# An order of stages for each engine, and its companions, in a two-phase recurrent-attention and expert kernel

## The chip, the cores and the metric

The kernel runs on one core of a Trainium2 chip. The metric is the device time of one execution in microseconds (us); lower is better. The kernel before takes 3317.39 us, the median of 3 runs (3314.16 to 3319.42).

## The reference, cut to what matters

```python
xn = layernorm(x)                                  # x: 4 x 2048 x 512, float32, 8192 tokens
# attention branch
mixed = silu(causal_conv4(xn @ W_qkv.T))           # depthwise, 4 taps; then q, k, v: 16 heads of 32
z = xn @ W_z.T
beta = sigmoid(xn @ W_b.T); g = -exp(A_log) * softplus(xn @ W_a.T + dt_bias)
q, k = l2norm(q) / sqrt(32), l2norm(k)
S = S * exp(g_t) + outer(k_t, v_t * b_t)           # one 32 x 32 state for each head
o_t = q_t @ S
s = (rmsnorm(o) * silu(z)) @ W_out.T
# expert branch: 8 experts, top 1, capacity 1024 tokens each
probs = softmax(xn @ W_sw + b_sw); factor = pmax / pmax
xs = xn * factor
final = where(keep, gelu(xs @ W1[e] + b1[e]) @ W2[e] + b2[e], xs)   # an unkept token gives xs itself
out = x + s * silu(final)
```

A token whose expert has been given 1024 earlier tokens is not kept: its row is x + s * silu(xs).

## The kernel before, in words

**Phase A** (`phase_a`, lines up to 1041) makes the attention branch, the routing and xs. The 8192 tokens are 32 groups of 256, and each group has two chunks of 128 tokens. A step works on group n, whose q, k and v are there, and beside it makes q, k and v of group n+1. The work is cut into named stages ("kT", "sc", "U", "PV", "inter", "unit", ...). One list, `STAGES`, is written out by hand, and all five engines walk through this same list; each does its own part of each stage and waits on semaphores for the others. `FRONT`, `FIRST`, `LAST` and `TAIL` are parts of that list for the ends of the loop. The names that matter below, with the lines of the profile:

- "unit" 0 to 5 (L464 to L466): TensorE makes 256 channels of q, k or v as 24 matmuls of 256 columns, each number split in two parts of fp32r (hi and lo), with three products. "z" 0 and 1 do the same for z. They take turns in the two PSUM banks pj0 and pj1. "out" (L464 to L466, bank_vt) is the output projection.
- "pre" (L664, L669, L670): ScalarE copies a unit out of PSUM to `pre` and writes the last tap of the convolution to its destination. GpSimd puts three halo columns in front (L1028) and saves the last three (L1033). "conv" (L903): VectorE adds the other three taps, two instructions for each, six for a unit. "silu" (L679) finishes it.
- "kT", "vT", "xT": transposes on TensorE. "gates" (L561): 16 matmuls of 80 columns, with the tokens as the loaded weights and the gate weights as what moves; then a chain of small VectorE operations (L803 to L820). "route" ranks the tokens within their experts, "factor" makes xs on GpSimd (L1007) and scatters the token numbers (L1019).
- "sc", "U", "PV" (L513, L524, L533): products within a chunk; "Sscan" (L768) carries the states; "inter" (L542): q times the states. For "inter" four DMAs a chunk spread q into `qdbd`, where each head has a block of its own and the other 96 rows are zero, so that all 128 rows of the array are used:

```python
mm = pe.matmul(bank["o"][h * HD:(h + 1) * HD, t * P + s * HD:t * P + (s + 1) * HD], qdbd[:, t, h, s * SUB:(s + 1) * SUB],
               S5[c][:, t * HD:(t + 1) * HD, s], start=False, stop=(t == QT - 1 and s == NS - 1), skip_group_check=True)
```

- "rms", "og", "oHi", "oLo": the norm of o, its transpose and its split for "out". In `TAIL`, GpSimd also gathers the first expert's rows at the place of "rms" (L988).
- "xr", "fd", "ob", "ob_out": for every token, kept or not, phase A makes the row x + s * silu(xs) (L688, L996, L999) and stores it to the output; phase B writes over the kept rows.

**Phase B** (`phase_b`) starts after a barrier of all engines (L154). Each of 8 experts has two passes (u) of 512 tokens, and a pass 16 steps f. In a step TensorE does "layer1" of f+1 (L1220, 12 matmuls of 512 columns) and then "layer2" of f (L1233, 12 matmuls). ScalarE does Gelu (L1287) and casts the hi parts (L1289, L1265, L1269); VectorE makes the lo parts (L1329, L1320, L1324). After a pass VectorE adds b2 (L1363). In steps 1 and 2 of the next pass ScalarE puts Silu on two tiles each (`gate`, L1274), GpSimd multiplies, adds and scatters each of the four tiles (`finish_rows`, L1154, L1156, L1190), then the SP queue loads new token numbers (L1145), GpSimd gathers the rows of the pass after (L1168, `xg`), and TensorE transposes them from step 8 on (`turn`, L1208).

## Time and profile before

| | |
|---|---|
| median of 3 runs | 3317.39 us |
| the profiled execution | 3321.89 us |
| its span, first to last instruction | 3319.8 us |
| TensorE busy | 3024.4 us (91%) |
| VectorE busy | 2195.3 us (66%) |
| ScalarE busy | 1879.1 us (57%) |
| GpSimd busy | 1155.3 us (35%) |
| mean granted TensorE clock | 0.956 |

The shares are means over two phases with different limits, so they have to be read by stretches of time. A busy TensorE is not one at its peak, since the profile overlaps its matmuls. PEclk is the clock that was granted, 1.0 for 2.4 GHz and 0.5 for 1.2 GHz.

### The profile page before, as it was taken

The page shows a single profiled execution, that of the slowest core. Times are in us where ns is not written, and L with a number is a line of the kernel's source. Part 1 is how long each engine was busy: PE and PEld are TensorE (multiplying, and loading weights), DVE is VectorE, ACT ScalarE, POOL GpSimd, SP SyncE. Part 2 cuts the span into 40 slices and gives each one's busy share as a digit, 9 for nine tenths or more (in the row PEclk, how much of TensorE's full clock was granted, in tenths as well). Part 3 has the DMA queues.
Part 4 walks back from the last instruction along what each step waited for, and adds up shares of the span by engine and source line. Part 5 has one row for each costly group of instructions (what it writes and reads, how often), then busy time and mean ns, then how long its engine had stood idle before and what let it go on. Part 6 is the DMA issues. An engine that isn't in the chain of part 4 may idle for free. (4 is left out here: it accounts for less than half of the span.)

```text
span 3319.8 us, 80346 instructions
## 1 busy us (share of the span) xinstructions
PE 3024.4 (91%) x29205; PEld 2609.2 (79%) x29205; DVE 2195.3 (66%) x4658; ACT 1879.1 (57%) x3160; POOL 1155.3 (35%) x1370
## 2 busy tenths in 40 slices
PE   6989898989899888988896799999999999999997
PEld 5878787878788788878785688888788887878886
DVE  5888888888898889888885344444444444444444
ACT  4656656666665666666664355555455555555553
POOL 2343434343443434343434232232233333322232
PEclk9989999999999999999997899999999999999999
DMA  2333324332324242323333422141412122221311
GB/s 86 99 103 94 114 82 110 86 114 82 114 82 120 81 118 82 113 86 110 90 99 94 146 80 89 39 152 44 149 33 96 47 98 67 92 82 40 133 45 48
DMA packets 233307, 302.09 MB, mean 91 GB/s; under 512 B 43641, under 2 KB 126201, under 8 KB 232945
## 3 DMA queue, kind: packets, MB, share of 16 engines
q1 hardware_dynamic: 210416, 243.63, 24.0%
q0 software_dynamic: 22528, 53.31, 5.0%
q8 instruction: 266, 4.36, 0.7%
q14 instruction: 97, 0.79, 0.1%
HBM read 192.11 MB, written 68.22 MB: 78 GB/s over the span
## 5 line engine op out<-in xcount | busy, mean ns | idle before, releaser
L464 PE MATMUL bank_pj<-xT_hi,wT_hi 128*128 128x256 f32 x2048 | 638.7, 312 | 82.3 <-issue 40.7
L1329 DVE TENSOR_TENSOR hid_lo<-hid,hid_hi 128x512 fp32r<-128x512 f32 x256 | 202.8, 792 | 624.5 <-ACT hid_hi L1289 624.5
L465 PE MATMUL bank_pj<-xT_lo,wT_hi 128*128 128x256 f32 x2048 | 609.0, 297 | 0.0
L466 PE MATMUL bank_pj<-xT_hi,wT_lo 128*128 128x256 f32 x2048 | 608.2, 297 | 0.0
L464 PEld LDWEIGHTS bank_pj<-xT_hi,wT_hi 128*128 128x128 f32 x2048 | 421.1, 206 | 124.5 <-issue 77.9
L465 PEld LDWEIGHTS bank_pj<-xT_lo,wT_hi 128*128 128x128 f32 x2048 | 422.6, 206 | 0.7
L466 PEld LDWEIGHTS bank_pj<-xT_hi,wT_lo 128*128 128x128 f32 x2048 | 420.5, 205 | 0.0
L903 DVE SCALAR_TENSOR_TENSOR kv<-pre,cw,kv 128x256 f32<-128x256 f32 x768 | 355.9, 511 | 9.2
L1154 POOL TENSOR_TENSOR s_rows<-s_rows,y 128x512 f32<-128x512 f32 x60 | 77.7, 1295 | 782.6 <-ACT y L1274 781.2
L1324 DVE TENSOR_TENSOR w_lo<-w_raw,w_hi 128x512 fp32r<-128x512 f32 x256 | 214.7, 839 | 137.2 <-ACT w_hi L1269 137.2
L1033 POOL COPY halo<-pre 128x6 f32<-128x6 f32 x192 | 74.8, 390 | 590.0 <-ACT pre L664 577.8
L1269 ACT CAST w_hi<-w_raw 128x512 fp32r<-128x512 f32 x256 | 159.3, 622 | 207.7 <-PE bank_sc L1233 207.7
L1287 ACT ACTIVATE hid<-bank_kv,b_e 128x512 f32<-128x512 f32 x128 | 88.3, 690 | 247.5 <-PE bank_kv L1220 247.3
L1320 DVE TENSOR_TENSOR w_lo<-w_raw,w_hi 128x512 fp32r<-128x512 f32 x256 | 214.4, 838 | 7.0 <-ACT w_hi L1265 7.0
L1233 PE MATMUL bank_pj<-w_hi,hid_hi 128*128 128x512 f32 x512 | 200.4, 391 | 12.8 <-DVE hid_lo L1329 12.8
L1287 ACT ACTIVATE hid<-bank_o,b_e 128x512 f32<-128x512 f32 x128 | 88.3, 690 | 216.7 <-PE bank_o L1220 216.5
L1220 PE MATMUL bank_kv<-bxT_hi,w_hi 128*128 128x512 f32 x512 | 204.3, 399 | 7.1 <-issue 7.1
L1220 PE MATMUL bank_o<-bxT_hi,w_hi 128*128 128x512 f32 x512 | 202.9, 396 | 1.5 <-DVE bxT_lo L1316 1.5
L664 ACT COPY pre<-bank_pj 128x512 f32<-128x512 f32 x192 | 112.3, 585 | 161.1 <-PE bank_pj L466 110.7
L1220 PE MATMUL bank_kv<-bxT_lo,w_hi 128*128 128x512 f32 x512 | 201.2, 393 | 0.0
L1220 PE MATMUL bank_kv<-bxT_hi,w_lo 128*128 128x512 f32 x512 | 201.2, 393 | 0.0
L1220 PE MATMUL bank_o<-bxT_hi,w_lo 128*128 128x512 f32 x512 | 200.1, 391 | 0.0
(239 smaller groups left out, 7977.7 us busy)
## 6 DMA issues: line engine op xcount, KB each, us to landing
...
qbd<-qc SPq DMA_DIRECT2D x256, 64.0 KB
EB<-e_tab SPq DMA_DIRECT2D x256, 64.0 KB, 2.2
cumbc<-cum_tab SPq DMA_DIRECT2D x128, 128.0 KB, 2.8
...
vbd<-v_tm SPq DMA_DIRECT2D x256, 64.0 KB, 2.0
qdbd<-cumbc SPq DMA_DIRECT2D x256, 64.0 KB, 2.1
```

The source lines that it names most:

```text
L464: pe.matmul(dst, ah, bh, start=i == 0, stop=False)
L465: pe.matmul(dst, ah, bl, start=False, stop=False)
L466: mm = pe.matmul(dst, al, bh, start=False, stop=i == len(pairs) - 1)
L664: act.copy(pre[c % 2][:, :, 3:3 + GT], bank[b][:, :].rearrange("p (j t) -> p j t", j=2)).then_inc(pre_ready, 1)
L903: dve.scalar_tensor_tensor(y[:, j, :], pre[c % 2][:, j, k:k + GT], cw[:, 2 * c + j, k:k + 1], y[:, j, :], ALU.mult, ALU.add).then_inc(conv ...
L1220: mm = pe.matmul(hbank[i][:, :], w[i][:, c, :], xt[a][:, c, :], start=(n == 0), stop=(n == 3 * KC - 1))
L1233: mm = pe.matmul(ybank[t][:, :], h[i][:, tk], w[i][:, :], start=(f == 0 and n == 0), stop=(f == FT - 1 and n == 2))
L1269: act.copy(w2_hi[f % 2][:, :], w2_raw[:, f, :]).then_inc(w2_hi_ready, 1)
L1287: act.activation(hid[i][:, :], hbank[i][:, :], ACT.Gelu, bias=b1_e[:, f:f + 1], scale=GELU_R).then_inc(hid_ready, 1)
L1320: dve.tensor_tensor(w1_lo[f % 2][:, :, :], w1_raw[:, :, f * P:(f + 1) * P], w1_hi[f % 2][:, :, :].bitcast(F32), ALU.subtract).then_inc(w1_ ...
L1324: dve.tensor_tensor(w2_lo[f % 2][:, :], w2_raw[:, f, :], w2_hi[f % 2][:, :].bitcast(F32), ALU.subtract).then_inc(w2_lo_ready, 1)
L1329: dve.tensor_tensor(hid_lo[f % 2][:, :], hid[f % 2][:, :], hid_hi[f % 2][:, :].bitcast(F32), ALU.subtract).then_inc(hid_lo_ready, 1)
```

## The change

The one list becomes five, one for each engine. Beside that:

- "gates" loads the gate weights into the array and moves the tokens (8 matmuls of 256 columns); ScalarE copies the result to `gw`, and a new stage "logits" turns it back with two small matmuls, which also add the hi and lo parts. The chain of small VectorE operations follows "logits". "route" adds its counts on TensorE with the running sum in `seen` (two small GpSimd additions), and VectorE has five small operations fewer in both stages together.
- "tap": the first tap of the convolution is made by ScalarE (two instructions a unit) and added by GpSimd; VectorE's "conv" has four instructions a unit in place of six. There are six `pre` buffers, so the halo comes from the buffer's own end and is not saved apart.
- "inter" takes the 32 rows of its head from `qd` and from the state. `qdbd` and its eight DMAs a group go.
- "xr", "fd", "ob" and "ob_out" go from phase A. Phase A stores instead a table of the unkept tokens (`drop_tab`, stages "slots" and "drop_out"). Phase B makes the rows x + s * silu(xs), four tiles of 128 tokens in each pass, in steps 2 to 14, and scatters only the unkept ones.
- In phase B silu(a) is computed as a/2 * (1 + tanh(a/2)): ScalarE does Tanh in place of Silu, and VectorE multiplies (`weigh`) before GpSimd may start.

The diff, cut to its core:

```diff
-STAGES = [
-    ("eb", 1), ("rms", "prev"), ("xr", "prev"), ("z", 0), ("qd", 0), ("stats", 0), ("xn", 0), ("D", 0), ("kT", 0), ("z", 1), ("og", "prev"),
-    ("xT", 0), ("k_sum", 0), ("qbd", 1), ("vbd", 0), ("kw", 0), ("norms", 0), ("oHi", "prev"), ("silu_z", 0), ("P", 0), ("vscale", 0), ("qdbd", 0),
-    ("oLo", "prev"), ("cd", 0), ("sc", 0), ("vT", 0), ("vp", 0), ("silu_z", 1), ("gates", 0), ("s_out", "prev"), ("D", 1), ("qdbd", 1), ("unit", 0),
-    ("out", "prev"), ("U", 0), ("vbd", 1), ("e_out", 0), ("softplus", 0), ("unit", 1), ("pre", 0), ("Sscan", 0), ("pre", 1), ("xr", 0), ("conv", 0),
-    ("kT", 1), ("norms", 1), ("PV", 0), ("unit", 2), ("silu", 0), ("vT", 1), ("k_sum", 1), ("conv", 1), ("qbd", "next"), ("inter", 0),
...
+ORDER = {
+    "PE": [
+        ("kT", 0), ("z", 0), ("z", 1), ("xT", 0), ("sc", 0), ("vT", 0), ("gates", 0), ("unit", 0), ("logits", 0), ("out", "prev"), ("route", 0),
+        ("unit", 1), ("kT", 1), ("U", 0), ("unit", 2), ("PV", 0), ("vT", 1), ("inter", 0), ("unit", 3), ("decays", 0), ("sc", 1), ("unit", 4),
+        ("U", 1), ("unit", 5), ("PV", 1), ("out", 0), ("inter", 1),
+    ],
+    "ACT": [
+        ("kT", 0), ("rms", "prev"), ("stats", 0), ("xn", 0), ("norms", 0), ("xT", 0), ("silu_z", 0), ("gates", 0), ("silu_z", 1), ("oHi", "prev"),
+        ("pre", 0), ("tap", 0), ("logits", 0), ("pre", 1), ("kT", 1), ("softplus", 0), ("U", 0), ("out", "prev"), ("norms", 1), ("tap", 1),
+        ("osq", 0), ("pre", 2), ("tap", 2), ("rms", 0), ("silu", 0), ("pre", 3), ("silu", 1), ("tap", 3), ("decays", 0), ("oHi", 0), ("U", 1),
+        ("pre", 4), ("squares", 0), ("silu", 2), ("tap", 4), ("silu", 3), ("pre", 5), ("tap", 5), ("out", 0), ("osq", 1), ("silu", 4), ("silu", 5),
+    ],
+    "DVE": [
+        ("rms", "prev"), ("stats", 0), ("xn", 0), ("k_sum", 0), ("og", "prev"), ("xT", 0), ("vscale", 0), ("D", 0), ("vp", 0), ("oLo", "prev"),
+        ("kw", 0), ("P", 0), ("logits", 0), ("D", 1), ("softplus", 0), ("route", 0), ("k_sum", 1), ("Sscan", 0), ("kw", 1), ("vscale", 1),
+        ("e_split", 0), ("conv", 0), ("factor", 0), ("vp", 1), ("rms", 0), ("conv", 1), ("og", 0), ("conv", 2), ("cumT", 0), ("P", 1), ("oLo", 0),
+        ("conv", 3), ("Sscan", 1), ("squares", 0), ("conv", 4), ("conv", 5),
+    ],
+    "POOL": [
+        ("halo", 0), ("halo", 1), ("halo", 2), ("qd", 0), ("og", "prev"), ("halo", 3), ("rms", "prev"), ("tap", 0), ("cd", 0), ("cd", 1),
+        ("halo", 4), ("tap", 1), ("slots", 0), ("tap", 2), ("route", 0), ("og", 0), ("tap", 3), ("factor", 0), ("halo", 5), ("tap", 4), ("tap", 5),
+    ],
...
                 elif kind == "inter":
-                    pe.wait_ge(qdbd_loaded, 64 * (g.chunk(c) + 1))
+                    pe.wait_ge(qd_ready, g.n + 1)
...
-                                mm = pe.matmul(bank["o"][h * HD:(h + 1) * HD, t * P + s * HD:t * P + (s + 1) * HD], qdbd[:, t, h, s * SUB:(s + 1) * SUB],
-                                               S5[c][:, t * HD:(t + 1) * HD, s], start=False, stop=(t == QT - 1 and s == NS - 1), skip_group_check=True)
+                                mm = pe.matmul(bank["o"][h * HD:(h + 1) * HD, t * P + s * HD:t * P + (s + 1) * HD], qd[h * HD:(h + 1) * HD, t, c * P + s * SUB:c * P + (s + 1) * SUB],
+                                               S5[c][h * HD:(h + 1) * HD, t * HD:(t + 1) * HD, s], start=False, stop=(t == QT - 1 and s == NS - 1), skip_group_check=True)
...
+                elif kind == "tap":
+                    U = NU * (g.n + 1) + c
+                    act.wait_ge(pre_ready, U + 1)
+                    after(act, first_tap_ready, U)
+                    for j in range(2):
+                        op = act.activation(tap0[:, j, :], pre[c][:, j, 0:GT], ACT.Copy, scale=cw[:, 2 * c + j, 0:1])
+                    op.then_inc(tap_ready, 1)
...
+                elif kind == "tap":
+                    pool.wait_ge(tap_ready, NU * (g.n + 1) + c + 1)
+                    y = unit_channels(nxt, c)
+                    pool.tensor_tensor(y, y, tap0[:, :, :], ALU.add).then_inc(first_tap_ready, 1)
...
+        def base_rows(u, a):
+            after(sp, base_scattered, 16 * ST * u)
+            sp.dma_start(drop[a][:, :, :], row(drop_u, u)).then_inc(drop_loaded, 16)
+            for t in range(ST):
+                for dst, src in ((base_x, x_i), (base_s, s_i), (base_f, xs_i)):
+                    sp.dma_start(dst[:, t, :], row(src, ST * u + t)).then_inc(base_loaded[t], 16)
...
     def finish_rows(eng, i, t):
-        eng.wait_ge(y_gated, i + 1)
+        eng.wait_ge(y_weighed, i + 1)
...
         def gate(u, tiles):
-                act.activation(y[:, t, :], y[:, t, :], ACT.Silu).then_inc(y_gated, 1)
+                act.activation(th[:, t, :], y[:, t, :], ACT.Tanh).then_inc(y_gated, 1)
...
+                    if f in BASE_AT:
+                        gate_base(u, [BASE_AT.index(f)])
...
+                    if f in (2, 3) and not (isinstance(u, int) and u == 0):
+                        for t in range(ST // 2 * (f - 2), ST // 2 * (f - 1)):
+                            weigh(u - 1, t)
+                    if f > BASE_AT[0] and f <= BASE_AT[0] + 3 * ST:
+                        base_row(u, (f - 1 - BASE_AT[0]) // 3, (f - 1 - BASE_AT[0]) % 3)
```

BASE_AT is (2, 5, 8, 11). `base_row` is one VectorE operation of 128x512 a step; `weigh` is one for each tile.

## Rows read from the trace of the kernel before

**Rows 1.** Windows, steady phase A, then phase B; busy us of PE, PEld, DVE, ACT, POOL; PEclk, DMA share, GB/s

```profile
900.00:1500.00 600.00, 535.68 (x7854) 482.98 (x7854) 516.90 (x1286) 376.76 (x666) 243.02 (x334) 0.95 0.35 102
2000.00:2600.00 600.00, 591.79 (x2645) 487.27 (x2643) 285.30 (x378) 323.52 (x506) 178.43 (x151) 1.00 0.25 85
```

**Rows 2.** The tile xT_hi on ScalarE, one instruction a group

```profile
L641 ACT CAST xT_hi<-bank_m x32: 586/587/588, 41.5 to 1720.6; 128x512 fp32r<-128x512 f32 x32
```

**Rows 3.** Groups of instructions by form, 800 to 1376 us, eleven groups of tokens

```profile
L903 DVE SCALAR_TENSOR_TENSOR kv<-pre,cw,kv 128x256 f32<-128x256 f32 x246 | 114.5, 513 | 2.9
...
L542 PE MATMUL bank_o<-S,qdbd 128*32 128x32 f32 x2688 | 45.6, 242 | 0.0
...
L679 ACT ACT_TABLE_LOAD x22 | 28.2, 1283 | 0.4
...
L978 POOL TENSOR_TENSOR og<-og,sz 128x512 f32<-128x512 f32 x21 | 27.0, 1288 | 0.1
...
L1033 POOL COPY halo<-pre 128x6 f32<-128x6 f32 x65 | 25.8, 396 | 197.3 <-ACT pre L664 193.0 <-POOL pre L1028 4.2
...
L669 ACT ACTIVATE kv<-bank_pj,cw 128x256 f32<-128x256 f32 x43 | 20.7, 482 | 0.0
```

**Rows 4.** Who waited for whom, 800 to 1376 us: total, times, longest

```profile
PE bank_o L533 <- DVE EB L762: 26.5, 11, 3.0
...
PE bank_pj L464 <- ACT sz L675: 15.1, 11, 1.4
...
PE bank_pj L464 <- issue: 14.2, 10, 2.0
```

**Rows 5.** Timeline of TensorE: a unit's first matmul, and the first one behind it

```profile
1020.37 0.39 PE L464 MATMUL bank_pj<-xT_hi,wT_hi 128*128 128x256 f32 x1 [1.37 <-ACT sz L675]
...
1023.31 0.40 PE L464 MATMUL bank_vt<-wT_hi,oT_hi 128*128 128x512 f32 x1
```

**Rows 6.** Timeline of GpSimd at the end of phase A

```profile
1811.83 1.10 POOL L988 DMA_INDIRECT xg<-xs_tab,first_tok  x1 [0.87 <-POOL xg L982]
...
1816.88 1.27 POOL L978 TENSOR_TENSOR og<-og,sz 128x512 f32<-128x512 f32 x1
```

**Rows 7.** Timeline of the SP queue at the end of phase A

```profile
1825.79 0.33 SPq L443 DMA_DIRECT2D s_tab<-s_sb  x1
1830.41 0.33 SPq L448 DMA_DIRECT2D out<-fd  x1
```

**Rows 8.** Timeline of phase B, step 1 of a pass, ScalarE

```profile
1951.64 1.28 ACT L1274 ACT_TABLE_LOAD   x1
```

**Rows 9.** Timeline of GpSimd in the same pass

```profile
1953.72 1.29 POOL L1154 TENSOR_TENSOR s_rows<-s_rows,y 128x512 f32<-128x512 f32 x1 [74.50 <-ACT y L1274]
...
1977.67 1.04 POOL L1168 DMA_INDIRECT xg<-xs_tab,first_tok  x1 [4.28 <-DMA first_tok<-tok_tab]
...
1981.86 1.00 POOL L1168 DMA_INDIRECT xg<-xs_tab,first_tok  x1 [0.30 <-issue]
```

**Rows 10.** Timeline of VectorE, step 2 of that pass

```profile
1956.77 0.69 DVE L1329 TENSOR_TENSOR hid_lo<-hid,hid_hi 128x512 fp32r<-128x512 f32 x1 [4.43 <-ACT hid_hi L1289]
...
1957.98 2.31 DVE L1324 TENSOR_TENSOR w_lo<-w_raw,w_hi 128x512 fp32r<-128x512 f32 x1
```

**Rows 11.** Timeline of TensorE, step 8 of that pass

```profile
1990.02 0.60 PE L1208 MATMUL bank_m<-ident,xg 128*128 128x128 f32 x4
```

**Rows 12.** Timeline of GpSimd, the pass after

```profile
2071.98 1.00 POOL L1168 DMA_INDIRECT xg<-xs_tab,btok  x1 [0.30 <-issue]
```

**Rows 13.** Timeline of TensorE, the pass after

```profile
2080.14 0.60 PE L1208 MATMUL bank_m<-ident,xg 128*128 128x128 f32 x4
```

**Rows 14.** DMA issues by line: count, median us from issue to landing

```profile
xg<-xs_tab,first_tok POOLq DMA_INDIRECT x32, 7.0
xg<-xs_tab,btok POOLq DMA_INDIRECT x32, 3.5
```

**Rows 15.** Who waited for whom, phase B

```profile
PE bank_pj L1233 <- DVE hid_lo L1329: 12.8, 14, 1.1
```

More of the change, by code:

```diff
@@ L44 @@
-NEXT = {"stats", "xn", "xT", "gates", "route", "factor", "softplus", "e_split", "decays", "cumT", "e_out", "spread", "xs_out", "unit", "pre", "conv", "silu",
-        "squares"}
-FRONT = [s for s in STAGES if s[0] in NEXT or s[1] == "next"]
-FIRST = [s for s in STAGES if s[1] != "prev"]
-LAST = [s for s in STAGES if s[0] not in NEXT and s[1] != "next"]
-TAIL = [s for s in STAGES if s[1] == "prev"]
+ORDER = {
[20 more added lines that the diff above has]
+    ],
+    "SP": [
+        ("eb", 1), ("xn", 0), ("qbd", 1), ("vbd", 0), ("drop_out", 0), ("vbd", 1), ("s_out", "prev"), ("cum_out", 0),
+        ("e_out", 0), ("qbd", "next"), ("cum_in", 0), ("spread", 0), ("s_out", 0), ("xs_out", 0),
+    ],
+}
@@ new lines, with part_of @@
+NEXT = {"stats", "xn", "xT", "gates", "logits", "route", "factor", "softplus", "e_split", "decays", "cumT", "e_out", "spread", "xs_out", "unit", "pre", "conv", "silu",
+        "squares", "tap", "halo", "slots", "drop_out", "cum_out", "cum_in"}
+FRONT, FIRST, WHOLE, LAST, TAIL = "front", "first", "whole", "last", "tail"
+def part_of(order, part):
+    return [s for s in order if {
+        FRONT: s[0] in NEXT or s[1] == "next",
+        FIRST: s[1] != "prev",
+        WHOLE: True,
+        LAST: s[0] not in NEXT and s[1] != "next",
+        TAIL: s[1] == "prev",
+    }[part]]
@@ L64, in fills_of @@
         "xT": [("m0", "x0"), ("kv", "x1")],
-        "gates": [("m0", "g")],
+        "gates": [("m0", "gw")],
+        "logits": [("m0", "g")],
         "route": [("m0", "r")],
@@ L94, in fill, with steps_of @@
     def fill(self, bank, name):
-        return self.base[bank] + (names_in(self.stages, bank).index(name) + 1)
+        return self.base[bank] + (names_in(part_of(ORDER["PE"], self.part), bank).index(name) + 1)
     def chunk(self, c):
         return 2 * self.n + {"prev": -1, "next": 2}.get(c, c)
-def steps_of(eng, groups, body, ahead=0):
-    body(Step(-1, -1, 1, FRONT, groups))
-    body(Step(0, 0, 0, FIRST, groups))
+def steps_of(eng, engine, groups, body, ahead=0):
+    body(Step(-1, -1, 1, FRONT, engine, groups))
+    body(Step(0, 0, 0, FIRST, engine, groups))
@@ L238, in phase_a @@
     tok = [sb(f"tok{i}", [P, 2], I32) for i in range(2)]
+    drop_f = sb("drop_f", [P, 2])
+    drop = [sb(f"drop{i}", [P, 2], I32) for i in range(2)]
     lsub = sb("lsub", [P, 2, E])
@@ L372, in body @@
                 kind, c = st[0], st[1]
-                if kind == "xn" and g.stages is not FRONT and not beyond:
+                if kind == "xn" and g.part != FRONT and not beyond:
                     sp.wait_ge(xn_ready, 2 * (g.n + 1))
@@ L642, in body @@
                 elif kind == "gates":
+                    act.wait_ge(filled["m0"], g.fill("m0", "gw"))
+                    act.copy(gw[:, :], bank["m0"][0:2 * NG, 0:GT]).then_inc(emptied["m0"], 1)
+                elif kind == "logits":
                     act.wait_ge(route_step, ROUTE * (g.n + 1) + 7)
@@ L978, in body @@
                     pool.tensor_tensor(og[:, :, :], og[:, :, :], sz[:, :, part * P:(part + 1) * P], ALU.mult).then_inc(og_ready, 1)
-                elif kind == "rms" and g.stages is TAIL:
+                elif kind == "rms" and g.part == TAIL:
                     pool.wait_ge(xn_ready, 2 * GROUPS)
@@ L1075, in phase_b @@
     y = sb("y", [P, ST, D])
+    base_x = sb("base_x", [P, ST, D])
+    base_s = sb("base_s", [P, ST, D])
+    base_f = sb("base_f", [P, ST, D])
+    base_th = [sb(f"base_th{i}", [P, D]) for i in range(2)]
+    th = sb("th", [P, ST, D])
+    b2_half = sb("b2_half", [P, D])
+    drop = [sb(f"bdrop{i}", [P, 2, 2], I32) for i in range(2)]
     tok = [first["tok"], sb("btok1", [P, ST], I32)]
```

309 lines of the change are left out of this document (158 added, 151 removed).

## The prediction, made before the changed kernel ran

> **What bounds the kernel now.** I read the windows first. In phase B TensorE is busy 591.8 of 600 us at a granted clock of 1.00: nothing but TensorE's own work or a new wait moves it. In steady phase A it is busy 535.7 of 600 us at 0.95, and VectorE is at 516.9, ScalarE at 376.8, GpSimd at 243.0 [rows 1]. The reader should see that no engine is full there: phase A is bound by the order of the stages. A group takes (1720.6 - 41.5) / 31 = 54.2 us [rows 2]. So per group TensorE is busy 48.4 us and idle 5.8 us. The clock of 0.95 means that a tenth of the time is at 1.2 GHz and not 2.4, which costs 0.05 x 54.2 = 2.7 us. TensorE's work at full clock is then some 45.7 us, and I take from this that a us of idle brought about 2.7 / 5.8 = 0.5 us of slow clock with it. VectorE's work is 46.7 us a group, ScalarE's 34.0, GpSimd's 22.0.
>
> The view of waits says where the idle time lies. "PV" waits 26.5 / 11 = 2.4 us a group for VectorE's product (L762), and a unit waits 15.1 / 11 = 1.4 us for the bank that ScalarE's Silu of z empties; another 1.4 us stands as "issue" in front of the first z of a step [rows 4]. The first is what one common list does: VectorE is held in front of P by stages that sit there for others.
>
> **The change, work by work, for a group.**
>
> TensorE. "gates" has 8 matmuls in place of 16; a matmul of 256 columns is started each 2.94 / 24 = 0.12 us [rows 5], and at that pitch 8 fewer save 1.0 us, against some 0.3 us for the two small ones of "logits" and one more in "route". "inter" keeps its number of matmuls (2688 / 21 = 128 each time, 45.6 / 21 = 2.2 us), with a quarter of the rows [rows 3]. No row shows such matmuls. Below, they could cost nearly nothing (up to 4.3 us less a group). Above, if the four heads take turns and don't overlap, 4 x 2.2 = 8.7 us each, 13 us more a group. The nearest row is "inter" itself, which also has 32 columns for each head and puts them in the same four strips of the bank, so I take no change. TensorE's work becomes 45.7 - 0.7 = 45.0 us: the floor of the period, worth 31 x 9.2 = 285 us.
>
> VectorE. Twelve conv instructions go. Six took 2.7 us by the nearest count (mean 513 ns with their overlap [rows 3]; I take 0.45 each), 5.4 us, and five small ones about 1 us: 46.7 becomes 40.3. That is the larger relief: VectorE was within 7.5 us of the period and had no room to be early for anyone.
>
> ScalarE. Two Silu of `fd` go (0.6 each) and, by reading off the order of its functions, two table loads a group: Sqrt, Silu, Exp, Sqrt, Silu, Sqrt, Silu becomes Sqrt, Silu, Exp, Sqrt, Silu; a load is 1.28 us [rows 3]. Twelve tap instructions come, 482 ns each and less with overlap [rows 3], say 0.4, and the copy to `gw`, 0.4: 34.0 - 1.3 - 2.6 + 4.8 + 0.4 = 35.3.
>
> GpSimd. Four products of "ob" go and six tap sums come, all of the form of 1288 ns, six halo copies of 396 ns go [rows 3], small operations come for some 1.3 us: 22.0 + 2.6 - 2.4 + 1.3 = 23.5. These sums read the memory that VectorE reads too; in phase B one VectorE operation beside GpSimd's work took 2.31 us and not 0.69 [rows 10]. GpSimd's total hardly grows, so I charge nothing for this and keep it for the range.
>
> SP issues 12 DMAs fewer a group (8 for qdbd, 2 xr, 2 out) and one more (the drop table), and "inter" waits for GpSimd's product directly. That is a shorter path, not one that sets the end.
>
> **The period.** I laid one group out in the new orders, TensorE's stages end to end, the others with their rows. Three places don't close. At the boundary the last tap goes ScalarE, GpSimd, VectorE, and holds VectorE's "rms", "stats" and "xn" behind "conv" 5; then comes a Sqrt load, the root and xn, so "xT" waits about 2.0 us behind z 1. The first unit waits about 0.3 us for Silu of z, whose table load stands behind the xT casts. "inter" 0 waits 0.2 us for the state scan. "PV" no longer waits: P is eight stages earlier on VectorE than PV on TensorE. So idle is 2.5 us where it was 5.8, and at the rate above it brings 1.2 us of slow clock. 45.0 + 2.5 + 1.2 gives 48.7 us. The bounds are 45.5 (no idle) and 52 (the walk misses as much as it found and the sums on GpSimd hold VectorE up). Gain: 31 x (54.2 - 48.7) = 170 us, from 68 to 270.
>
> **The end of phase A.** GpSimd's last "og" starts at 1816.88, behind the gather for the first expert, which began before 1811.83 [rows 6]; in the new list "og" stands ahead of it, which gives back about 7 us (the clearing and four gathers), all on the last chain. Behind s_tab's store at 1825.79 the row of `fd` still had to be made and stored at 1830.41 [rows 7]: 4.6 us go. In the last step two table loads and `fd` between "osq" and "rms" go, 3.2 us, and once more partly. Together 17 us. Start-up I leave at nothing: the same 20 weight blocks set it, with a few us either way.
>
> **Phase B: what the new gate moves.** Here the change adds a wait. GpSimd's first finishing product began at 1953.72 [rows 9], 2.1 us behind the start of Silu's table load at 1951.64 [rows 8]. Now it needs VectorE's `weigh`, which stands in step 2 behind hid_lo and both w_lo; by the rows those end no sooner than 1957.98 less a little for the loads that go, and 0.69 for itself gives 1958.4: 4.7 us later. Behind it everything is a chain: four tiles of products and scatters, the token numbers, then the gather of the next pass's rows on GpSimd's queue, and for these TensorE waits in step 8. In a pass that also loads weights, the last gather was issued at 1981.86 and takes 7.0 us to land [rows 9, 14], 1988.9; TensorE wanted it at 1990.02 [rows 11]. Slack 1.1 us, less 0.9 because the wait for hid_lo [rows 15] ahead of it goes: TensorE now waits 4.7 - 1.1 + 0.9 = 4.5 us, seven times. In the other passes it landed at 2071.98 + 3.5 = 2075.5 for 2080.14 [rows 12 to 14]: 0 to 1 us. That is 32 + 3 = 35 us, and with slow clock at 0.5 for each us, 52 us. Bounds: nothing if VectorE comes earlier than I read it; 100 us if each gap costs a longer slow stretch.
>
> In return the table loads between Gelu and Silu may go, which caused the 12.8 us of waits for hid_lo [rows 15]; VectorE's 16 new operations a pass partly bring them back, so I take -6. The new base rows are hidden: TensorE-bound steps of 5.4 us leave VectorE more than half idle (285 of 600 us [rows 1]), and their loads are asked for two steps ahead. Without that cover the first would hold ScalarE, and Gelu behind it. The end gets 2 us longer by `weigh`, inside the rounding.
>
> **Sum**, against the profiled 3321.9 us: - 170 - 17 + 52 - 6 = 3181; the median of the runs is 4.5 us below the profiled one, so 3176 us.
>
> **Rivals.**
> 1. *Forecast, with the wait in step 8*: 3176, chance 0.5.
> 2. *The heads of "inter" take turns.* For it: they share a bank. Against it: they are in different strips of rows and of columns. At four times, 64 x 6.5 = 416 us more: 3592. It decides from (3317 - 3176) / 64 = 2.2 us more for each "inter". Chance 0.08.
> 3. *The step 8 wait doesn't come*, since VectorE reaches `weigh` sooner or the queue has room: 3176 - 52 = 3124, chance 0.22.
> 4. *Tanh isn't in Gelu's table*: 64 x 2 loads; two tiles with two loads made a wait of up to 1.1 us [rows 15], one tile some 0.5, so 64 x 0.5 + 6 = 38 more with its clock: 3214, chance 0.08.
> 5. *Phase A hardly moves*: the longer tap path or GpSimd beside VectorE keeps the period at 53 or more: 3317 - 37 - 17 + 46 = 3309 and up. For it: conv now waits for three engines. Against it: VectorE has 6.4 us less work. Chance 0.12, a third of it slower.
>
> **Numbers.** The range of 8 in 10 leaves out rival 2 and most of 5: 3080 to 3275. A measurement of this kernel tells about 0.2% from no change. Faster: cases 1, 3, 4 and most of 5, 0.87; same 0.02; slower 0.11.
>
> **What would show it.** Right: an xT period near 48.7 us; granted clock in steady phase A 0.97 or more; no wait of PV for VectorE; "inter" still at 2.2 us; five table loads a group; the xT transpose as the largest wait; in phase B a wait of L1208's successor for the gathered rows of 4 to 5 us in every second pass. Wrong: an "inter" above 4 us, VectorE's conv mean well above 513 ns, ScalarE waiting for base rows, or table loads around Tanh.

## The result, and the profile after

The changed kernel takes 3286.53 us (median of 4 runs, 3284.07 to 3290.26) against 3318.4 us (4 runs) before: ratio 0.9901, 95% interval 0.9882 to 0.9919. It is 1% faster, where 3176 us and 4% were forecast. The profiled execution takes 3284.07 us, 37.8 us less than the one before; 141 were forecast.

Windows of the changed kernel; the columns are those of [rows 1], and below them the tile of [rows 2].

```profile
900.00:1500.00 600.00, 535.00 (x8065) 481.16 (x8065) 516.00 (x1124) 397.98 (x791) 286.54 (x343) 0.95 0.27 74
2000.00:2600.00 600.00, 578.12 (x2556) 476.56 (x2555) 346.04 (x469) 290.63 (x485) 212.44 (x183) 0.98 0.33 111
```

```profile
L656 ACT CAST xT_hi<-bank_m x32: 586/586/587, 42.7 to 1657.2; 128x512 fp32r<-128x512 f32 x32
```

A group takes (1657.2 - 42.7) / 31 = 52.1 us where 48.7 were forecast and 54.2 were measured before. In steady phase A TensorE is no busier in a window than before (535.0 of 600 us against 535.7), at the same clock of 0.95: it has less to do in a group (535.0 / 600 x 52.1 = 46.5 us for 48.4) and idles as large a share, 5.6 us a group for 5.8. VectorE is busy 516.0 of 600, as before, so 516.0 / 600 x 52.1 = 44.8 us a group, and not 40.3. Phase B is at 0.98 and no longer full.

Groups of instructions by form, 800 to 1376 us (eleven groups of tokens), as in [rows 3].

```profile
L911 DVE SCALAR_TENSOR_TENSOR kv<-pre,cw,kv 128x256 f32<-128x256 f32 x175 | 112.3, 686 | 6.2 <-POOL kv L1047 4.7
...
L1047 POOL TENSOR_TENSOR kv<-kv,tap 128x512 f32<-128x512 f32 x44 | 64.6, 1468 | 33.5 <-ACT tap L693 32.9
...
L551 PE MATMUL bank_o<-S,cumbc 32*32 32x32 f32 x2816 | 47.8, 233 | 4.1 <-issue 4.1
...
L652 ACT ACT_TABLE_LOAD x11 | 14.1, 1283 | 0.2
```

The mean of a conv instruction on k and v went from 513 to 686 ns, on q from 480 to 534; "inter" is at 47.8 / 22 = 2.2 us, as before. The table load stands for five such rows, each x11.

Who waited for whom, the same stretch, as in [rows 4], and then phase B (from 1860 us), as in [rows 15].

```profile
PE bank_m L560 <- ACT xn L632: 18.6, 6, 3.3
PE bank_kt L505 <- issue: 13.1, 3, 5.0
PE bank_kv L532 <- DMA vbd<-v_tm: 10.3, 7, 3.7
PE bank_kt L505 <- ACT kv L703: 9.5, 2, 4.8
PE bank_o L551 <- issue: 4.1, 6, 1.4
PE bank_o L541 <- DVE EB L780: 2.9, 3, 1.2
```

```profile
PE bank_m L1252 <- DMA xg<-xs_tab,first_tok: 36.1, 7, 6.2
PE bank_m L1252 <- DMA xg<-xs_tab,btok: 11.5, 6, 2.9
```

The wait of "PV" for VectorE has gone from 26.5 to 2.9 us. What stands instead is most of all at the boundary of a step: "kT" 0 (13.1 + 9.5 us in five groups) and "xT" (18.6 us in the other six). In phase B TensorE waits for the gathered rows in step 8, 36.1 / 7 = 5.2 us in every pass that loads weights and 11.5 / 6 = 1.9 us in six of the others.

The SP queue's first entry of phase B gives the lengths of the phases.

```profile
1754.85 0.34 SPq L1140 DMA_DIRECT2D b_rows<-in_b  x1
```

Before, it stood at 1836.20. Of these 81.3 us the 31 periods give 1679.1 - 1614.5 = 64.6, the end of phase A 18.0, and the start takes 1.2. From there to the last instruction phase B has 1527.5 us against 1483.6: 43.9 us longer.

### The profile page after: what moved, and what is told of

Its sections match the earlier page's. It is cut to its first block and busy times, and to the rows that moved or that the text cites. A ratio compares the mean times of both kernels' runs of the same rounds, so it can differ in the third digit from the quotient of the medians.

```text
span 3282.3 us, 80248 instructions
## 1 busy us (share of the span) xinstructions
PE 2985.0 (91%) x29109; PEld 2572.3 (78%) x29109; DVE 2322.4 (71%) x4378; ACT 1862.1 (57%) x3448; POOL 1328.6 (40%) x1439
## 3 DMA queue, kind: packets, MB, share of 16 engines
q1 hardware_dynamic: 191728, 243.69, 23.8%
## 5 line engine op out<-in xcount | busy, mean ns | idle before, releaser
L472 PE MATMUL bank_pj<-xT_hi,wT_hi 128*128 128x256 f32 x2048 | 615.4, 300 | 4.6 <-ACT sz L699 4.4
L473 PE MATMUL bank_pj<-xT_lo,wT_hi 128*128 128x256 f32 x2048 | 593.2, 290 | 0.0
L474 PE MATMUL bank_pj<-xT_hi,wT_lo 128*128 128x256 f32 x2048 | 591.4, 289 | 0.0
L472 PEld LDWEIGHTS bank_pj<-xT_hi,wT_hi 128*128 128x128 f32 x2048 | 406.8, 199 | 30.6 <-issue 19.0
L473 PEld LDWEIGHTS bank_pj<-xT_lo,wT_hi 128*128 128x128 f32 x2048 | 407.0, 199 | 0.3 <-issue 0.3
L474 PEld LDWEIGHTS bank_pj<-xT_hi,wT_lo 128*128 128x128 f32 x2048 | 406.3, 198 | 0.0
L911 DVE SCALAR_TENSOR_TENSOR kv<-pre,cw,kv 128x256 f32<-128x256 f32 x512 | 326.4, 682 | 18.6 <-POOL kv L1047 14.1
L1222 POOL DMA_INDIRECT out<-base_x,bdrop x64 | 65.6, 1024 | 484.3 <-DVE base_x L1395 474.8
L1047 POOL TENSOR_TENSOR kv<-kv,tap 128x512 f32<-128x512 f32 x128 | 191.1, 1493 | 94.7 <-ACT tap L693 93.4
L1047 POOL TENSOR_TENSOR qc<-qc,tap 128x512 f32<-128x512 f32 x64 | 98.7, 1541 | 281.2 <-ACT tap L693 281.2
```

Source lines behind the costliest of these rows:

```text
L472: pe.matmul(dst, ah, bh, start=i == 0, stop=False)
L473: pe.matmul(dst, ah, bl, start=False, stop=False)
L474: mm = pe.matmul(dst, al, bh, start=False, stop=i == len(pairs) - 1)
L911: dve.scalar_tensor_tensor(y[:, j, :], pre[c][:, j, k:k + GT], cw[:, 2 * c + j, k:k + 1], y[:, j, :], ALU.mult, ALU.add).then_inc(conv_ste ...
L1047: pool.tensor_tensor(y, y, tap0[:, :, :], ALU.add).then_inc(first_tap_ready, 1)
```

## Experiments

All start from the changed kernel. The ratio is to the kernel before, measured beside each. "Period" is the distance of the xT casts, "phase B" reaches from b_rows to the end of the span; both are of the profiled execution.

| run | median us | ratio, 95% interval | period | phase B |
|---|---|---|---|---|
| changed kernel | 3286.5 | 0.990, 0.988 to 0.992 | 52.08 | 1527.5 |
| 1 tap on VectorE | 3285.4 | 0.989, 0.985 to 0.994 | 52.46 | 1527.6 |
| 2 xs before og | 3300.8 | 0.995, 0.993 to 0.997 | 52.37 | 1527.3 |
| 3 no tap sum | 3203.7 | 0.965, 0.960 to 0.970 | 49.37 | 1528.2 |
| 4 turn two steps later | 3217.6 | 0.969, 0.965 to 0.973 | 52.28 | 1457.0 |
| 5 moments a step ahead | 3281.2 | 0.986, 0.984 to 0.989 | 52.06 | 1527.8 |
| 6 a sum beside | 3265.5 | 0.981, 0.978 to 0.984 | 51.55 | 1527.4 |
| 7 weigh first | 3218.6 | 0.967, 0.965 to 0.970 | 52.45 | 1457.5 |
| 8 no sum, four groups a turn | 3184.3 | 0.957, 0.955 to 0.960 | 48.70 | 1535.5 |
| 9 four groups a turn | 3272.5 | 0.987, 0.984 to 0.990 | 51.55 | 1535.5 |
| 10 moments ahead, four a turn, weigh first | 3196.3 | 0.964, 0.961 to 0.967 | 51.33 | 1469.8 |
| 11 as 10, tap on VectorE | 3228.2 | 0.975, 0.971 to 0.978 | 52.11 | 1469.7 |
| 12 weigh first, four a turn on four engines | 3204.3 | 0.967, 0.964 to 0.970 | 51.22 | 1471.6 |
| 13 zeros written beside | 3220.0 | 0.970, 0.966 to 0.974 | 50.05 | 1528.3 |
| 14 no sum, ten groups a turn | 3181.4 | 0.959, 0.955 to 0.963 | 48.05 | 1551.5 |
| 15 as 10, ten groups a turn | 3195.8 | 0.963, 0.960 to 0.967 | 50.98 | 1466.5 |

The changed kernel and runs 4 and 7 have the same phase A; their periods are 52.08, 52.28 and 52.45. So a difference under 0.4 us of one profiled execution says nothing. The kernel before took 3313 to 3325 us in the sessions of these runs, so medians of two sessions compare to some 12 us, and the ratios are the better guide. The output of runs 3, 6, 8, 13 and 14 lacks the oldest tap.

### The oldest tap: runs 1, 3, 6 and 13

**Run 1**, the tap back on VectorE; ScalarE's and GpSimd's "tap" go, and conv waits for "pre" and the bank instead of GpSimd:

```diff
-                    for k in (1, 2):
+                    for k in (0, 1, 2):
...
-                    pool.tensor_tensor(y, y, tap0[:, :, :], ALU.add).then_inc(first_tap_ready, 1)
```

> The oldest tap goes back to VectorE: twelve more conv instructions there (12 x 0.45 = 5.4 us a group), no tap instructions on ScalarE, no tap sums on GpSimd. Theory A (GpSimd's sums stretch VectorE's conv): the conv mean falls from 686 to about 500 ns, which gives back some 4.5 us of stretch, VectorE ends near 45.7 us a group, and the hand-overs in front of conv 4 and 5 go: period about 51.5 us instead of 52.1, time about 3270. Theory B (what counts is VectorE's own number of instructions): VectorE goes to 50 us a group and the period to 54 or more: 3340 and up.

3285.4 us and a period of 52.46: no difference. The conv mean is down to 551 ns, but with twelve more of them a group, and VectorE is busy 525.0 of 600 us, 45.9 us a group: theory A's 45.7, and not the 50 of theory B, which is out. The 16 us that A forecast didn't come: here the sum costs about the same on either engine.

**Run 3**, the sum left out:

```diff
-                    pool.tensor_tensor(y, y, tap0[:, :, :], ALU.add).then_inc(first_tap_ready, 1)
...
-                    dve.wait_ge(first_tap_ready, U + 1)
+                    dve.wait_ge(tap_ready, U + 1)
```

> GpSimd's six sums of the oldest tap are left out (the output lacks that tap); ScalarE still computes it, and conv waits for ScalarE. Theory A (the sums cost by stretching VectorE and by the hand-over in front of conv): VectorE's busy time falls from 44.8 to about 41 us a group, the conv mean to about 480 ns, the period to about 50: 3286 - 31 x 2.1 = about 3220. Theory B (the sums are hidden, the idle time has other causes): period 51.8 to 52.1, time 3277 to 3286.

Window and casts of run 3:

```profile
900.00:1500.00 600.00, 564.05 (x8669) 508.20 (x8661) 493.70 (x1208) 417.25 (x837) 192.55 (x299) 0.97 0.28 76
```

```profile
L656 ACT CAST xT_hi<-bank_m x32: 585/585/587, 43.8 to 1574.4; 128x512 fp32r<-128x512 f32 x32
```

The period is (1574.4 - 43.8) / 31 = 49.4, VectorE is busy 493.7 / 600 x 49.4 = 40.6 us a group, and the waits for xT are gone. This is close to the forecast of 48.7 us and 40.3 us: the forecast described a kernel in which the sums are free. Six sums of some 1.5 us a group are worth 2.7 us of period, 83 us of the kernel. Conv's mean is 583 ns, and not 480 as expected: GpSimd's other products are still beside it.

**Run 6**, a sum of the same form beside, for which conv doesn't wait (ScalarE's next tap still does):

```diff
-                    pool.tensor_tensor(y, y, tap0[:, :, :], ALU.add).then_inc(first_tap_ready, 1)
+                    pool.tensor_tensor(spare[:, :, :], tap0[:, :, :], tap0[:, :, :], ALU.add).then_inc(first_tap_ready, 1)
...
-                    dve.wait_ge(first_tap_ready, U + 1)
+                    dve.wait_ge(tap_ready, U + 1)
```

> GpSimd does a sum of the same form and at the same place in its order, but of the tap tile with itself into a spare tile, and conv doesn't wait for it (the output lacks the oldest tap, as in the run without sums). So the memory that it takes beside VectorE stays, the hand-over goes. Theory A (the sums cost by stretching VectorE's work): conv mean stays near 640 to 690 ns, period near 52, time 3270 to 3290. Theory B (they cost by the hand-over ScalarE to GpSimd to VectorE): conv mean may be stretched, but period near 49.5 us and time near 3205, as without sums.

**Run 13**, the same, but GpSimd only writes (the edit is shown against run 6):

```diff
-                    pool.tensor_tensor(spare[:, :, :], tap0[:, :, :], tap0[:, :, :], ALU.add).then_inc(first_tap_ready, 1)
+                    pool.sem_inc(pool_held, 1)
+                    pool.memset(spare[:, :, :], 0.0).then_inc(first_tap_ready, 1)
```

> As the run with a sum beside (conv doesn't wait for GpSimd, the oldest tap is missing from the output), but GpSimd fills the spare tile with zeros instead of adding: it writes the tile and reads nothing. Theory A (what stops VectorE's conv, which reads two tiles of SBUF, is GpSimd's reading): conv mean near 583 ns, period near 49.4 us, time near 3204, as without sums. Theory B (any GpSimd work beside it, or its writing, stretches conv): conv mean 620 to 660 ns, period near 51.5, time 3255 to 3270.

Groups over the whole execution: run 3, run 6 and then run 13.

```profile
L910 DVE SCALAR_TENSOR_TENSOR kv<-pre,cw,kv 128x256 f32<-128x256 f32 x512 | 275.6, 583 | 5.4 <-ACT tap L692 0.9
```

```profile
L912 DVE SCALAR_TENSOR_TENSOR kv<-pre,cw,kv 128x256 f32<-128x256 f32 x512 | 314.7, 659 | 4.8 <-ACT tap L694 0.2
...
L1047 POOL TENSOR_TENSOR spare<-tap 128x512 f32<-128x512 f32 x192 | 240.0, 1250 | 390.0 <-ACT tap L694 389.2
```

```profile
L912 DVE SCALAR_TENSOR_TENSOR kv<-pre,cw,kv 128x256 f32<-128x256 f32 x512 | 257.2, 546 | 8.0 <-ACT tap L694 2.1
...
L1048 POOL MEMSET spare<- 128x512 f32 x192 | 101.6, 529 | 494.2 <-ACT tap L694 494.1
```

With the sum beside, for which VectorE doesn't wait, conv takes 659 ns and the period is 51.55: 2.2 of the 2.7 us are still paid, by the medians 62 of 83 us. ScalarE waited for the spare sum only 4.7 us in 1200. So the hand-over from ScalarE by GpSimd to VectorE, which was on the forecast's path, is the small part, and the sum's running beside VectorE the large one. With zeros written in its place conv takes 546 ns and the period is 50.05: theory A in conv's mean, with a time (3220.0) between the two.

A fill is shorter than a sum (529 ns against 1250), so the means alone don't settle it; single instructions of the traces do (300 to 1500 us). A conv instruction with no GpSimd work beside it takes 475 to 480 ns. The 107 of run 13 that have mostly the fill beside them take 477 ns, with 303 ns of GpSimd work beside each; the 86 of the changed kernel that have mostly the sum beside them take 1153 ns, with 1111 ns of it. The writing leaves conv alone.

It doesn't leave all of VectorE alone. The second of the three small products of "e_split", in the changed kernel, without sums (run 3) and with the fill (run 13):

```profile
L896 DVE TENSOR_SCALAR e<-e_raw,mask x32: 226/1307/1311, 59.0 to 1676.2; 128x16 f32<-128x16 f32 x32
```

```profile
L895 DVE TENSOR_SCALAR e<-e_raw,mask x32: 220/222/228, 60.4 to 1593.7; 128x16 f32<-128x16 f32 x32
```

```profile
L897 DVE TENSOR_SCALAR e<-e_raw,mask x32: 229/562/564, 59.2 to 1613.2; 128x16 f32<-128x16 f32 x32
```

A sum starts right behind it, and it ends with the sum, 1.1 us later than without; the fill stretches the three products together by 1.0 us a group. So of the 4.2 us by which VectorE's work grows over run 3, conv has only half (about 2.1). The 0.7 us of period that run 13 has over run 3 stand as waits of "U" for the spread of v (19.7 us in 1200 against 6.5); that e_split's delay causes them isn't shown.

How it looks in the changed kernel: VectorE, then GpSimd, 1058 to 1067 us.

```profile
1058.58 4.08 DVE L911 SCALAR_TENSOR_TENSOR kv<-pre,cw,kv 128x256 f32<-128x256 f32 x4
...
1064.37 1.78 DVE L911 SCALAR_TENSOR_TENSOR kv<-pre,cw,kv 128x256 f32<-128x256 f32 x4
```

```profile
1058.88 1.27 POOL L988 TENSOR_TENSOR og<-og,sz 128x512 f32<-128x512 f32 x1 [3.09 <-ACT kv L687]
1060.19 1.36 POOL L1047 TENSOR_TENSOR kv<-kv,tap 128x512 f32<-128x512 f32 x1
1061.54 2.14 POOL L1015 TENSOR_SCALAR xs<-xn,factor 128x512 f32<-128x512 f32 x2
1063.65 1.65 POOL L1042 TENSOR_TENSOR pre<-pre,keep_halo 128x6 f32<-128x6 f32 x1
```

The four conv instructions of a unit take 1.78 us beside the small halo product (128x6) and 4.08 beside the large ones, 2.3 us more. One by one they are 0.44, 1.50, 1.37 and 0.91 us long: the second ran beside "og", the third beside the sum, the fourth beside xs. That is 2.3 us more for some 3.7 us of GpSimd work on tiles of 128x512. The Trainium skill, "SBUF — State Buffer", section "Who interferes with whom", says that a VectorE instruction with two inputs in SBUF contends with a GpSimd instruction that reads SBUF, not with one that only writes it. For conv the runs agree: 659 ns beside reading sums, 546 beside writes.

### The order around the boundary: runs 2 and 5

**Run 2**:

```diff
-        ("halo", 4), ("tap", 1), ("slots", 0), ("tap", 2), ("route", 0), ("og", 0), ("tap", 3), ("factor", 0), ("halo", 5), ("tap", 4), ("tap", 5),
+        ("halo", 4), ("tap", 1), ("slots", 0), ("tap", 2), ("route", 0), ("factor", 0), ("og", 0), ("tap", 3), ("halo", 5), ("tap", 4), ("tap", 5),
```

> GpSimd's two products xs stand ahead of og 0 instead of behind tap 3; nothing else changes. Theory A (the late chain at the step boundary, in which ScalarE's squares wait up to 2.6 us for xs): that wait goes, TensorE's wait for xT (18.6 us in 11 groups) falls below 8, and the period falls by about 1 us with its slow clock: 3286 - 45 = about 3240. Theory B (unit 5's bank and the tap path set that chain, squares only fill a gap): no change within 0.2%, 3280 to 3293; if the earlier xs stretches conv 1 and delays og, up to 3300.

The 45 us didn't come. It is slower than the changed kernel by 14 us (10 runs, the intervals of the ratios lie apart), with conv's mean over the whole execution at 702 ns for 682: the third case of what was expected. Waits of its TensorE, 800 to 1376 us:

```profile
PE bank_kt L505 <- ACT kv L703: 19.1, 4, 4.9
PE bank_m L560 <- ACT xn L632: 12.4, 6, 3.1
```

xT waits less, by 6 us in eleven groups, but kT as long as before, in every second group. Lateness alone doesn't explain that pattern; it led to runs 8 and 9.

**Run 5** makes the moments and scales of the layer norm one step earlier; ScalarE's root goes behind rms 0 likewise, and the code of both stages is moved to fit. VectorE's list alone is shown:

```diff
-        ("rms", "prev"), ("stats", 0), ("xn", 0), ("k_sum", 0), ("og", "prev"), ("xT", 0), ("vscale", 0), ("D", 0), ("vp", 0), ("oLo", "prev"),
+        ("rms", "prev"), ("k_sum", 0), ("og", "prev"), ("xT", 0), ("vscale", 0), ("D", 0), ("vp", 0), ("oLo", "prev"),
...
-        ("e_split", 0), ("conv", 0), ("factor", 0), ("vp", 1), ("rms", 0), ("conv", 1), ("og", 0), ("conv", 2), ("cumT", 0), ("P", 1), ("oLo", 0),
+        ("e_split", 0), ("stats", 0), ("conv", 0), ("factor", 0), ("vp", 1), ("rms", 0), ("conv", 1), ("og", 0), ("xn", 0), ("conv", 2), ("cumT", 0), ("P", 1), ("oLo", 0),
```

> The layer norm's moments and scales of a group are made one step earlier (stats in front of conv 0, their root beside rms 0, xn's scales behind og 0), so that at the step boundary xn waits for neither conv 4 and 5 nor a Sqrt load; the work is the same. Theory A (the chain tap sum, conv 4 and 5, stats, Sqrt, xn at the boundary is what keeps TensorE): the waits for xT (31.0 us in 23 groups) go, with their slow clock 1.5 to 2 us a group: about 3230. Theory B (behind xT the next wait stands at once, for vT or for the state of the chunk, since VectorE as a whole is too slow): less than 15 us, 3271 and up.

Theory B: 3281.2 us, where it said 3271 and up. Waits of run 5, 300 to 1500 us:

```profile
PE bank_kt L505 <- issue: 30.6, 8, 5.1
PE bank_kv L532 <- DMA vbd<-v_tm: 30.1, 17, 4.3
PE bank_o L541 <- DVE EB L799: 21.3, 16, 1.6
PE bank_kt L505 <- ACT kv L710: 18.7, 4, 4.9
...
PE bank_m L560 <- ACT xn L639: 11.5, 10, 1.3
```

The waits for xT fell from 31.0 to 11.5 us, and those of "PV" rose from 5.5 to 21.3, those of "U" from 24.9 to 30.1: the lateness moved from one stage to others.

### TensorE's loop: runs 8, 9 and 14

**Runs 8, 9 and 14** unroll TensorE's loop over groups, runs 8 and 14 without the tap sums, run 9 with them. The edit for four groups a turn; ten have five pairs in place of two:

```diff
-    with eng.Fori(0, pairs) as i:
-        body(Step(2 * i + 1, i, 1, WHOLE, engine, groups))
-        body(Step(2 * i + 2, i + 1, 0, WHOLE, engine, groups))
+    if engine in ("PE",):
+        pairs = pairs // 2 * 2
+        with eng.Fori(0, pairs // 2) as i:
+            for j in range(2):
+                body(Step(4 * i + 2 * j + 1, 2 * i + j, 1, WHOLE, engine, groups))
+                body(Step(4 * i + 2 * j + 2, 2 * i + j + 1, 0, WHOLE, engine, groups))
+    else:
...
```

> As the run without tap sums (3204 us, period 49.4 us, in which TensorE's only large idle time is 3.3 to 5.0 us in front of kT 0 in every second group, put down to issue), with TensorE's loop unrolled to four groups a turn instead of two; no other engine is changed. Theory A (that idle time is the turn of TensorE's own loop): it comes in every fourth group only, 12 waits in 1200 us become 6, the period falls by about 1 us with its clock: about 3175. Theory B (something that comes every second group on another engine or queue): 12 waits as before, 3200 to 3207.

> The changed kernel with TensorE's loop unrolled to four groups a turn; the tap sums stay. Theory A (idle time of the loop's turn and the late chain at the boundary cover each other: where the 4.8 us of the turn go, xT is 3.1 us late): 12 waits in front of kT become 6, those for xT grow from 31 to 45 to 50 us in 1200, the period falls by (4.8 - 3.1) / 4 with its clock, 0.5 us: about 3270. Theory B (they add up): the period falls by 1.1 us and more, 3235 to 3250.

> As without tap sums, with TensorE's loop of ten groups a turn. Two groups a turn gave 12 waits in front of kT 0 in 1200 us and a period of 49.4 us, four gave 6 and 48.7. Theory A (each turn of the loop costs about 4.2 us of idle time and some slow clock, and nothing else hangs on the length of the code): 2 or 3 waits, period 48.2 to 48.4, time about 3170. Theory B (a longer body costs in other places what fewer turns save): waits put down to issue appear elsewhere, time 3180 or more.

Waits in front of kT 0, 300 to 1500 us, without sums: two groups a turn (run 3), four (run 8), ten (run 14).

```profile
PE bank_kt L505 <- issue: 49.5, 12, 5.0
```

```profile
PE bank_kt L512 <- issue: 25.0, 6, 4.5
```

```profile
PE bank_kt L512 <- issue: 8.2, 2, 4.1
```

12, 6 and 2 waits of 4.1 us: they are the turns of TensorE's own loop. Periods 49.37, 48.70, 48.05. From two to ten groups a turn 0.4 turns a group go, for 1.32 us: 3.3 us a turn. It isn't all of the 4.1 us and their slow clock, since waits for Silu of z grow as the turns go (12.8, 25.4 and 31.9 us in 1200). Run 8 is theory A with 0.7 us where 1 was said; run 14 is theory A in phase A (2 waits, 48.05), and theory B in its time (3181.4), because phase B got longer. The Trainium skill, "Runtime: NRT & Kernel Launch", section "Instruction fetch mechanics", says that a taken branch whose target is not in the current window of instructions forces a fetch before the engine can go on. The pattern agrees; whether the time goes into a fetch or into other work of the turn no run here shows. Before, the turn cost less; waits of the kernel before in the same 1200 us:

```profile
PE bank_pj L464 <- issue: 31.2, 22, 2.1
```

These 22 waits stand two or so at a time in every second group, so they are the 11 turns, at 2.8 us each: 31.2 us against 50.8 (27.0 + 23.8, both of kT 0, in 12 waits) after. Why the turn is dearer in the new order is open. With the sums in place (run 9) the gain is 0.5 us, as theory A said, and waits for xT grow from 31.0 to 38.4 us (45 to 50 were expected): turn and lateness cover each other.

The price: with TensorE's unrolled code phase B, of which no line was changed, is 7 to 8 us longer with four groups a turn (runs 8 and 9) and 23 us with ten (run 14). It isn't the length alone: against run 7 it is 12 to 14 us longer with four groups (runs 10 to 12) and 9 us with ten (run 15). TensorE there waits 7.6 to 9.0 us in all runs with unrolled code for "issue" in front of layer1, as it did in the kernel before (7.1). Why is open.

### The wait in step 8: runs 4 and 7

```diff
-    TURN = FT // 2
+    TURN = FT // 2 + 2
```

> The transposes of the next pass's rows stand in steps 10 to 13 of a pass instead of 8 to 11. Theory A (the gathered rows land 4 to 6 us after step 8 wants them and nothing else is late in phase B): the waits for xg (36.1 + 5.6 us) and most of those put down to issue go, phase B is 40 to 50 us shorter: about 3240. Theory B (the gather is later than two steps of 10.8 us in all, or the wait shifts to the casts of the last transposes, which now stand just ahead of the next pass's first matmuls): no more than 15 us, 3270 and up.

**Run 7** leaves TURN and does `weigh` earlier:

```diff
+                    if f in (2, 3) and not (isinstance(u, int) and u == 0):
+                        for t in range(ST // 2 * (f - 2), ST // 2 * (f - 1)):
+                            weigh(u - 1, t)
                     if f > 0:
                         split_hid(k, f)
...
-                    if f in (2, 3) and not (isinstance(u, int) and u == 0):
-                        for t in range(ST // 2 * (f - 2), ST // 2 * (f - 1)):
-                            weigh(u - 1, t)
```

> In phase B VectorE does the two weigh of steps 2 and 3 ahead of hid_lo and the two w_lo of the step instead of behind them. Theory A (the chain from the first weigh through GpSimd's products and scatters to the gather sets the wait in step 8): the first product starts 2.5 to 3 us earlier, the wait for xg in passes that load weights falls from 5.2 to 2.2 to 2.7 us and in the others from 1.9 to nothing: 30 us less waiting and slow clock, about 3255. Theory B (the token numbers on SP's queue or the gather's own time set it): waits as before, 3280 to 3290; hid_lo 1.3 us later may cost a few us on top.

Window of phase B in run 7; then GpSimd's first product of a pass, in the changed kernel and in run 7.

```profile
2000.00:2600.00 600.00, 599.93 (x2702) 496.62 (x2701) 363.39 (x496) 306.26 (x512) 217.52 (x186) 1.00 0.34 116
```

```profile
1974.14 1.59 POOL L1191 TENSOR_TENSOR s_rows<-s_rows,y 128x512 f32<-128x512 f32 x1 [20.06 <-DVE y L1400]
```

```profile
1974.90 1.60 POOL L1191 TENSOR_TENSOR s_rows<-s_rows,y 128x512 f32<-128x512 f32 x1 [14.69 <-DVE y L1400]
```

Both do away with all waits for the gathered rows, and phase B is 70 us shorter either way. In run 7 the product comes 5.4 us sooner after the same previous work (14.69 us for 20.06), a little more than the 5.2 us that TensorE waited. Theory A of both runs in kind, and too small in size: it gave 40 to 50 and 30 us. The waits that the profile lists are 36.1 + 11.5 = 47.6 us. The expectations left out most of the rest: the granted clock was 0.98 over 600 us and is now 1.00, and at the forecast's rate of 0.5 us for each us of waiting, 47.6 x 1.5 = 71 us.

### Versions that beat both kernels: runs 10, 11, 12 and 15

> A version made of three parts: moments one step ahead (alone: nothing), TensorE's loop of four groups a turn, weigh first (alone: 3219). Theory A (the three waits at the boundary stand one behind the other, so that only all of them together give the time back): phase B 66 us shorter, the period 50.5 to 51: 3170 to 3185. Theory B (VectorE with the stretch by GpSimd's sums bounds phase A near 52): 3205 to 3220.

> As the version before it, with the oldest tap on VectorE and no tap sums on GpSimd. Theory A (the sum costs VectorE as much on GpSimd as on VectorE itself): within 10 us of the version with the sum on GpSimd. Theory B (with the boundary cleared, the stretch decides, and VectorE alone is quicker): 15 to 40 us faster than it. If VectorE's own load decides: 15 us or more slower.

> Weigh first, and the loops of TensorE, ScalarE, VectorE and GpSimd all of four groups a turn. Theory A (the turn costs on TensorE alone, since only there is the stream of instructions dense): as weigh first with TensorE's loop alone, 3219 - 16 = about 3203. Theory B (the turns of the others make the chain at the boundary late too): the xT waits fall below 20 us in 1200 and the time to 3180 or less.

> The fastest version so far (moments one step ahead, weigh first, all taps computed, 3196 us) with ten groups a turn instead of four. Theory A (turns and VectorE's lateness cover each other, so that only a part is given back): period 51.0 to 51.2, 3185 to 3193. Theory B (they add up): period 50.6, 3175. If the longer code costs elsewhere: 3196 or more.

Run 10 puts the edits of runs 5, 9 and 7 together, run 11 adds that of run 1, run 12 has the edit of run 7 and four groups a turn on TensorE, ScalarE, VectorE and GpSimd, run 15 is run 10 with ten groups a turn. Run 10 takes 3196.3 us, 3.6% less than the kernel before and 2.7% less than the changed one (3196.3 / 3286.5, from two sessions); run 15 is no faster. Run 10 lies between its theories, with a period of 51.33; its three parts gave 68, 14 and 5 us alone, 87 in sum, and 90 together, so they don't help each other to any amount that shows. Run 12 is as theory A has it (3203 forecast, 3204.3 measured); against run 9, from the same session, it gains 68 us, of which phase B has 64, so the turns of the other engines cost nothing that shows. Run 11 is 32 us slower than run 10, which is the third case written down for it, VectorE's own load: VectorE is busy 45.5 us a group in run 11 and 43.4 in run 10, and the waits for xT are 34.8 us in 1200 for 10.8. Here the sum is better on GpSimd. The two largest rows of the waits of run 10, 300 to 1500 us:

```profile
PE bank_kv L539 <- DMA vbd<-v_tm: 36.4, 15, 4.2
PE bank_o L548 <- DVE EB L806: 17.1, 14, 1.6
```

They are "U" and "PV". Beside them kT 0 has 24.2 us in two rows, Silu of z 13.2 and xT 10.8.

## Why the prediction was wrong

**The period of a group: the step that failed.** It was "I charge nothing for this and keep it for the range", of GpSimd's sums beside VectorE. VectorE's work was put at 40.3 us; it is 40.6 with the sums left out and 44.8 with them. The sums cost 2.7 us a group (run 3), 2.2 of them without conv waiting for them (run 6). TensorE's own work came out as forecast (46.5 us a group with its slow clock, for 45.0 + 1.2); its idle time is 5.6 us a group and not 2.5: 2.1 at kT 0, 1.7 at xT, 0.9 at "U", the rest small. The evidence stood in the prediction itself: one VectorE operation of 2.31 us and not 0.69 beside GpSimd's work [rows 10], and the bound of 52 us named this cause and came out.

**A second term was dropped.** "Another 1.4 us stands as issue in front of the first z" [rows 4] was read and then not carried into the new period. It is the turn of TensorE's loop; it grew to 50.8 us in 23 groups, 2.2 us a group, and halving the number of turns gives 0.5 to 0.7 us (runs 8 and 9). The idle time that was forecast, 2.5 us, was to lie at xT and Silu of z. xT waits 18.6 / 11 = 1.7 us a group (2.0 forecast); without the sums it waits for nothing, and the turn is what is left. So that run 3 comes within 0.7 us of the forecast period is in part luck: its idle time (36 us in 600, 3.0 us a group for 2.5) lies elsewhere than forecast. The two terms overlap, and together they more than fill the 3.4 us between 48.7 and 52.1: 31 x 3.4 = 105 us, of a total error of 3284 - 3181 = 103.

**Clock.** The granted clock stayed at 0.95, as the idle time did; it is 0.97 in run 3. Forecast for 48.7 us was 0.97 and more.

**The rest of phase A.** "PV" no longer waits (2.9 us): right. Its end gave 18 us where 17 were forecast. "inter" is unchanged at 2.2 us, so rival 2 is out. Its fourfold price had no ground: the matmuls of "inter" start 15 ns apart in either kernel, which is what 32 columns take at the pitch of a unit's (0.12 us for 256), so the times fit heads that come one after another in both. For the same reason the rule of the Trainium skill's page "TensorEngine Tiling (Array Packing)", section "Restrictions and Gotchas", is neither borne out nor refuted: no run here shows that two row strips wrote the bank at once, only that 32 rows cost no more than 128. There are five table loads a group, as read.

**Phase B** came out at +43.9 us for a forecast of +46, by two errors that cancel. The wait in step 8 comes as forecast (5.2 us where 4.5 was worked out; in the other passes 1.9 for 0 to 1), but costs 70 us and not 52 (runs 4 and 7): the waits are 47.6 us where 35 were summed, and the rate for the clock, half a us on top of each, was right. And the part without it is 1457.3 - 1483.6 = -26 us and not -6: TensorE had been idle 1300 - 1281.1 = 18.9 us between 1900 and 3200 us before, and is idle 0.1 us in run 7, which is the waits for hid_lo (11.7 us) and those put down to issue in front of layer1 (7.1). The 56 table loads that stood in these 1300 us are gone too; that they caused the waits was argued and not tried. Rival 4 is out: no table load stands beside Tanh in phase B. The base rows were hidden, as said. Rival 3, no wait in step 8, is what runs 4 and 7 made by an edit (3218 us for its 3124, with phase A as it was).

Rival 5 names what happened, GpSimd beside VectorE, though its size (a period of 53, 3309 us and up) is above the measured 52.1 and 3286.5. It had a chance of 0.12. Its "for" (GpSimd beside VectorE) was the stronger half, and its "against" counted the work that leaves VectorE without the time that comes back as stretch. The range ended at 3275, while the prediction's own bound of 52 us for the period gives 3176 + 31 x 3.3 = 3278 with all else as forecast: the range was drawn tighter than its bounds.
